# Sums added two steps later, attention's SiLU one step later, and early loads issued by ScalarE

**Profiler page.** The page is one execution under the profiler, slowest core; times in us unless marked ns, Lnnn a source line. Parts: engine busy times, 40 slices in busy tenths (PEclk is TensorE's granted clock), DMA queues, the critical chain, the costliest instruction groups (busy, mean ns, idle before and its releaser), DMA issues.

```text
span 1867.3 us, 29386 instructions
## 1 busy us (share of the span) xinstructions
PE 1629.1 (87%) x6406; PEld 1099.9 (59%) x6406; DVE 1412.2 (76%) x5503; ACT 1119.3 (60%) x2092; POOL 1227.1 (66%) x864
## 2 busy tenths in 40 slices
PE   8788999999999967676675169999999999999998
PEld 4355666666666635454454046666666666666666
DVE  7986777777777639777776497888888888888873
ACT  0155555556666522222222378889889889989984
POOL 3246777777777646888887765666666666666650
PEclk9999999999999987878777679999999999999999
DMA  9997666666666655555556678999999999999981
GB/s 370 419 415 244 175 175 174 174 174 175 177 177 185 195 136 115 118 111 108 113 115 126 136 200 248 255 266 271 269 268 268 267 270 267 267 268 269 274 230 75
DMA packets 148023, 398.67 MB, mean 214 GB/s; under 512 B 20144, under 2 KB 56756, under 8 KB 147974
## 3 DMA queue, kind: packets, MB, share of 16 engines
q1 hardware_dynamic: 89830, 280.18, 43.8%
q0 software_dynamic: 56416, 115.46, 32.8%
q10 hardware_dynamic: 1728, 2.50, 0.4%
HBM read 217.84 MB, written 180.23 MB: 213 GB/s over the span
## 4 chain that ended last, share of the span: by engine, by line
PE 27%; POOL 25%; issue 13%; DMA 11%; DVE 10%; ACT 7%; another core or an unknown queue 4%; SPq 3%; ACTq 0%; DVEq 0%; POOLq 0%
POOL sums_dram L488 9%; DMA out_dram<-cg 8%; PE bank L1361 6%; PE bank L1350 6%; POOL kept L578 6%; PE bank L1246 4%; POOL cg L492 4%; POOL b_rs L484 4%; ACT z L1054 4%; DVE cg L958 3%; PE bank L1178 2%; PE bank L1253 2%; PE bank L1340 2%; SPq L394 1%
## 5 line engine op out<-in xcount | busy, mean ns | idle before, releaser
L1350 PE MATMUL bank<-kept,w 128*128 128x512 f32 x784 | 355.4, 596 | 0.0
L1361 PE MATMUL bank<-w_sb,kept 128*128 128x256 f32 x1568 | 354.3, 379 | 0.0
L578 POOL TENSOR_TENSOR kept<-kept 128x1024 f32<-128x1024 f32 x98 | 232.4, 2371 | 183.4 <-DVE cg L958 183.4
L1361 PEld LDWEIGHTS bank<-w_sb,kept 128*128 128x128 f32 x1568 | 297.9, 190 | 81.9 <-issue 46.4
L488 POOL DMA_INDIRECT sums_dram<-ub,sidx x148 | 244.1, 1649 | 91.3 <-issue 42.3
L1314 PE MATMUL bank<-cg,en 128*128 128x256 f32 x386 | 132.8, 489 | 124.7 <-issue 80.6
L484 POOL TENSOR_TENSOR b_rs<-b_ve,minus_half 128x8 f32<-128x8 f32 x102 | 210.5, 2064 | 28.7 <-DVE b_ve L975 28.7
L1350 PEld LDWEIGHTS bank<-kept,w 128*128 128x128 f32 x784 | 142.6, 192 | 142.3 <-issue 142.3
L1145 ACT ACTIVATE kept<-kept,b_nb,b_rs 128x256 f32<-128x256 f32 x392 | 202.2, 588 | 21.9 <-DVE b_nb L948 21.9
L1246 PE MATMUL bank<-qkv_w,zT 128*128 128x512 f32 x392 | 192.0, 612 | 21.4 <-DVE msg L815 18.0
L1135 ACT ACTIVATE kept<-kept,b_nb,b_rs 128x256 f32<-128x256 f32 x392 | 202.2, 589 | 12.5 <-DVE b_nb L948 12.5
(11 more groups left out here) (172 smaller groups left out, 3260.3 us busy)
## 6 DMA issues: line engine op xcount, KB each, us to landing
sums_dram<-cg SPq DMA_DIRECT2D x196, 512.0 KB
kept<-in_x_dram SPq DMA_DIRECT2D x97, 512.0 KB, 5.7
kept<-sums_dram POOLq DMA_DIRECT2D x97, 512.0 KB, 9.8
cg<-sums_dram SPq DMA_DIRECT2D x97, 512.0 KB, 8.7
out_dram<-cg SPq DMA_DIRECT2D x97, 512.0 KB, 9.8
row_d<-in_dst_dram SPq DMA_DIRECT2D x49, 128.0 KB
row_k<-keys_dram SPq DMA_DIRECT2D x24, 256.0 KB
row_s<-in_src_dram SPq DMA_DIRECT2D x24, 256.0 KB
```

What stands on the lines that cost most here:

```text
L578: pool.tensor_tensor(X1[k.slot(8)], X[k.slot(4)], H[k.slot(2)], ALU.add).then_inc(g_xh, 1)
L1350: ins = pe.matmul(bank[:, 2 + m, :], w01[:, c, m * P:(m + 1) * P], hT[k.slot(2)][:, c * GN:(c + 1) * GN], start=(c == 0), stop=(c == KC - 1))
L1361: ins = pe.matmul(to, rT[k.slot(2)][:, c * GN + j * P:c * GN + (j + 1) * P], w2_sb[:, c, :], start=False, stop=(c == KC - 1), skip_group_c ...
```

**Old kernel.**

| what | us |
|---|---|
| median of three executions (1869.59 to 1871.85) | 1871.58 |
| the profiled execution | 1868.97 |
| its span in the trace | 1867.3 |
| TensorE busy, of the span | 1629.1 |
| VectorE busy | 1412.2 |
| GpSimd busy | 1227.1 |
| ScalarE busy | 1119.3 |

**Computes.**

```python
h  = relu(layernorm(x))
xn = layernorm(h) * ln_g + ln_b
q, k, v = xn @ Wq.T + bq, xn @ Wk.T + bk, xn @ Wv.T + bv
dk = silu(edge_attr @ Wdk.T + bdk)
dv = silu(edge_attr @ Wdv.T + bdv)
attn = silu(sum(q[dst] * k[src] * dk, axis=1)) * cosine_cutoff(edge_weight)
msg  = v[src] * dv * attn[:, None]
agg  = segment_sum(msg, dst)          # 50,000 rows
x    = x + h + agg @ Wo.T + bo
```

**Change tried.** The addition of pair k is issued in GpSimd's step k + 9 instead of k + 7, and its rows wait in one of four buffers instead of two; two of the four are tiles that only the second layer used. The SiLU of the attention of a pair moves on ScalarE from the end of one step to the next step, behind the first eviction of turned rows. Pairs two to five are loaded from ScalarE's queue; before, pairs two and three were loaded from SyncE's queue among the fills, and the later ones behind all fills. ScalarE's loop holds four steps instead of two.

```diff
+SCATTER_LAG = 9
+LOADED = 6
-        UB = [UB4[:, i, :] for i in range(4)]
+        UB = [UB4[:, 2 * i:2 * i + 2, :].rearrange("p a d -> p (a d)") for i in range(2)] + [e[3][:, :] for e in EN]
...
+        def load_pair(eng, k):
+
+            q = k.slot(2)
+            if k.within(EP):
+                if k.past(2):
+
+                    pass_on(eng, (m_D, k.value(-1, 2)))
+                eng.dma_start(aT[q][0:R, :], edge_attr[:, bass.ds(k.value(0, 2 * P), 2 * P)]).then_inc(m_attr[q], 16)
+                if k.past(2):
+
+                    pass_on(eng, (m_eq, k.value(-1)))
+                eng.dma_start(row_d[q][:, :],
+                              dst[bass.ds(k.value(0, 2 * P), 2 * P)].rearrange("(a e) -> a e", a=1)
+                              .broadcast_to([P, 2 * P])).then_inc(m_row[q], 16)
...
             def load_edges(s):
+                if s.past(LOADED):
+                    load_pair(sp, s)
...
             for k in range(2):
-                load_edges(Step(k))
+                load_pair(sp, Step(k))
...
             for i in range(NG):
-                if i in (LOADS_AT, LOADS_AT + 12):
-                    load_edges(Step(2 + (i - LOADS_AT) // 12))
                 sp.dma_start(group(sums0, Step(i)), rows_b).then_inc(s_fill, 16)
...
-                k = p - 7
+                k = p - SCATTER_LAG
                 if 0 <= k < EP:
                     pool.wait_ge(m_UB, k + 1)
...
-                        scatter_add(sums0, sidx[:, 2 * k + i:2 * k + i + 1], UB[2 * (k % 2) + i], last_row, m_sc)
+                        scatter_add(sums0, sidx[:, 2 * k + i:2 * k + i + 1], UB[k % 4][:, i * D:(i + 1) * D], last_row, m_sc)
...
-            for p in range(EP + MESSAGE_STEPS):
+            for p in range(EP + SCATTER_LAG):
...
                 if s.back(4).within(EP):
                     turned(0)
+                k = s.back(5)
+                if k.within(EP):
+                    act.wait_ge(m_at, k.value(1, 2))
+                    if k.past(2):
+                        act.wait_ge(m_aa, k.value(-1))
+                    act.activation(sa[k.slot(2)][:, :], at[k.slot(2)][:, :], ACT.Silu).then_inc(m_sa, 1)
                 k = s.back(7)
                 if k.within(EP):
                     act.wait_ge(m_U, k.value(1))
-                    if k.past(2):
-                        act.wait_ge(m_sc, k.value(-1, 32))
-                    act.activation(UB4[:, 2 * k.slot(2):2 * k.slot(2) + 2, :].rearrange("p a d -> p (a d)"),
-                                   bank[:, 6, :], ACT.Copy).then_inc(m_UB, 1)
+                    if k.past(4):
+                        act.wait_ge(m_sc, k.value(-3, 32))
+                    act.activation(UB[k.slot(4)], bank[:, 6, :], ACT.Copy).then_inc(m_UB, 1)
...
                     silu_d(0)
+                if s.reg is None and 2 <= s.off - 3 < LOADED:
+                    load_pair(act, s.back(3))
...
-                k = s.back(4)
-                if k.within(EP):
-                    act.wait_ge(m_at, k.value(1, 2))
-                    if k.past(2):
-                        act.wait_ge(m_aa, k.value(-1))
-                    act.activation(sa[k.slot(2)][:, :], at[k.slot(2)][:, :], ACT.Silu).then_inc(m_sa, 1)
-
-            run_steps(act, EP, MESSAGE_STEPS, 2, 2, messages)
+
+            run_steps(act, EP, MESSAGE_STEPS, 4, 4, messages)
```

More of the change, by code:

```diff
@@ L31 @@
 HOT_STEP = 6
-LOADS_AT = 72
+LOADED = 6
 CUTOFF = 5.0
@@ L363, in load_edges @@
             def load_edges(s):
-                k = s
-                q = k.slot(2)
-                if k.within(EP):
-                    if k.past(2):
-                        pass_on(sp, (m_D, k.value(-1, 2)))
-                    sp.dma_start(aT[q][0:R, :], edge_attr[:, bass.ds(k.value(0, 2 * P), 2 * P)]
-                                 ).then_inc(m_attr[q], 16)
-                    if k.past(2):
[L374 to L377, removed]
+                if s.past(LOADED):
+                    load_pair(sp, s)
                 k = s.back(LATER)
```

**Outcome.** The kernel now needs 1.2% more time.

The changed kernel takes 1892.32 us (median of four, 1888.64 to 1893.58) against 1870.76 us before (four executions): a ratio of 1.0120, 95% interval 1.0103 to 1.0137, so 21.6 us slower. The pair of traces differs by 24.6 us (spans 1891.9 and 1867.3), a little more than the medians.

What follows compares the result with a forecast made beforehand. Three places with different limits: waits at the start, a steady part with nearly no TensorE slack, and the queue of additions at the end. 1871.6 - 10 + 16 + 4 = 1881.6, rounded to 1881 us, range 1860 to 1894 us.

Steps and rivals of the forecast that it cites:

- All three places of the prediction: Start, steady part and end, between about 110 and 690 us: 10 us gained, 16 us lost, 4 us lost.
- The steady loss: Steps of 11.4 us with TensorE nearly without slack: the moved SiLU costs 0.4 us over 40 steps, 16 us lost.
- this discount: Steady part: projection 0.8 us later, about 0.5 us where ScalarE is late, other waits absorb part; 0.4 us counted.
- The new boundary: Steady part: SiLU after the turned rows' eviction near 272.3, messages near 272.8, projection near 273.35 instead of 272.53.
- The end: Last pair's addition waits for the one before; two more pairs stand in the queue of additions, 4 us lost.
- The start: GpSimd's 12.15 us wait for fills and TensorE's for the fifth pair's attributes both go; 10 us gained.
- The buffers in steady state: Steady part: the two more buffers bring nothing, since GpSimd finds its rows ready.
- The other side: Steady part: later SiLU absorbed, only the start's gain left, 1862 us; faster by over 0.2% was given 0.28.

**Why the prediction was right in direction and too small.**

The prediction was 1881 us (its terms add up to 1881.6) in a range of 1860 to 1894 us: some 10 us slower, where 21.6 us were measured. All three places of the prediction were the right ones; both losses were sized too small, and the gain too large. In the traces, which lie 24.6 us apart, the end was 6.4 us worse than forecast, the steady part 5.2 us worse, and the start gained 2.4 us less.

**The main cause.** The SiLU of the attention, moved behind ScalarE's eviction of turned rows, is the cause of the slowdown. With this move alone, made in the kernel before, the kernel took 1892.19 us, the same as the whole change (1892.32 us); with the SiLU put back and all the rest kept it took 1869.1 us, against 1870.8 to 1871.4 us before. The eviction can't start before TensorE's last transposes of the step have ended, and behind it come the SiLU, the product with the cutoff, the message, and then the projection, which must not overwrite the bank that the message reads. In the traces the projection started on average 2.32 us after those transposes started, against 1.82 us before the change, and 1.63 us in the kernel that has the SiLU in the next step but ahead of the eviction. That kernel took 1865.6 us, so it is the order on ScalarE that costs, not the step in which the SiLU stands.

The Trainium skill, page "PSUM — Partial Sum Buffer", section "Engine vs sequencer instructions", says that ScalarE's queue is strictly first in, first out. The trace agrees: the attention sums of the step stood ready at about 267.6 us, and the SiLU, 0.2 us long, still started at 268.88, behind an eviction that began at 268.41.

**The steady loss: 16 us forecast, 21.2 us measured.** The prediction read a delay of 0.8 us from one boundary between steps, put 0.5 us for steps in which ScalarE is late, and then took off a part as absorbed by other waits: 0.4 us over 40 steps. Measured were 0.49 us over 43 steps. The failed term is this discount, which was estimated and came out too large. The new boundary was forecast nearly right: the projection at 273.35, 2.26 us after the start of the transposes at 271.09, where 2.32 us were measured on average. What was not read is the mean of the old one. Before the change the projection started 1.44 us after the transposes at the boundary that was read, but 1.82 us after them on average over 44 boundaries; at 16 of them it was under 1.5 us, where the SiLU came early, and at 12 over 2.1 us, where ScalarE was late and little was left to lose. After the change it was at least 2.10 us at every boundary: VectorE waited for the SiLU 17.2 us in 31 waits before, and 78.0 us in 43 waits after, once in every step and 1.8 us each. With the 9.6 us that TensorE takes from a projection to the next last transposes, 9.6 + 1.82 gives the old step of 11.44 us and 9.6 + 2.32 the new one of 11.94 us, but for rounding. With the forecast 2.26 us and the old mean the loss would have been 0.44 us over 43 steps, 19 us.

**The end: 4 us forecast, 10.4 us measured.** That the additions are a queue at the end, and that two more pairs stand in it, was right. The price was not worked out. The program makes each pair's addition wait until the one before it has landed, since both may add to the same row, and at the end such a link takes 6.5 us (684.32 - 677.84 before, 708.61 - 702.09 after). Two links are 13 us, less what fits between the last steps. Measured from the last normalization to the second layer's first gather, the end took 36.9 us before, 47.3 us after, 48.8 us with the SiLU put back, and 36.7 us with the SiLU put back and the additions seven steps behind again. With the SiLU put back the two pairs cost 12.1 us (48.8 - 36.7). The mis-sized term is the price of one link.

The Trainium skill, page "DMA: Bandwidth & Descriptors", section "Anatomy of one DMA — SWDGE (gpsimd) path", gives about 2.0 us plus the bytes over 436 GB/s for one transfer from GpSimd. For one chunk of 128 KB an estimate from that page is 2.3 us. The trace has 3.85 us to the landing of a chunk that is added to rows in DRAM, counted from the start of its issue, which takes GpSimd 1.65 us; counted from the end of the issue it is 2.2 us. For the link the whole 3.85 us count, and the measurement decides.

**The start: 10 us forecast, 7.6 us measured.** GpSimd stood 12.15 us until the fills had landed, and TensorE 6.34 us until the fifth pair's attributes had; both waits went. The gain was 9.9 us where the SiLU was put back, and 7.6 us with it moved, since the late SiLU lengthens these steps too. The later additions are needed for it: with ScalarE's loads but additions seven steps behind, and the SiLU put back, only 1.3 us were gained. The 10 us were in part luck. The prediction had VectorE let GpSimd go on some 2 us into the wait; it was 6.4 us (GpSimd idle until 147.26). Against that, the two additions that stood ahead of the power, 3.0 us from 153.63 to 156.63, went too, so the power came 9.4 us earlier. There is a part that the prediction did not see. After its stand TensorE ran the next two groups at half speed, 2.07 and 3.62 us instead of 1.02 and 1.96 us. The granted clock was 0.50 from 154 to 159 us, the lower level of 1.2 GHz, after TensorE had run nothing from 147.8 to 154.1 us; after the change both groups took their usual time.

**The buffers in steady state: nothing forecast, nothing measured.** With the SiLU put back, the four buffers, the lag of nine and ScalarE's loop of four steps gave 11.44 us a step, as before.

**The other side.** The named way to a faster kernel was that the later SiLU is absorbed because ScalarE uses the time to evict. ScalarE waits for the attention sums only 3.0 us in all before the change, in 43 steps, so there was almost nothing to win there. The 1862 us named for that case also left out the loss at the end, which comes with the later additions whatever the SiLU does.

**What to carry to other kernels.**

When a short instruction moves behind another on an engine that works in order, it inherits everything that the other waits for: write down the new cycle from that wait round to itself, add up its rows, and compare the sum with the mean step before, over many steps. One boundary is not enough, as it can be one of the quick ones. And a lag that lets a pipeline start early leaves as many more items to drain at the end: price it with one link of the drain, above all where each link waits for a DMA to land, and compare it with the gain at the start.

**What the runs showed that was not expected.**

- The SiLU in the next step but ahead of the eviction gives 11.25 us a step, and at the end of the step 11.44 us, with the same order of instructions on ScalarE apart from the loop's boundary. TensorE's idle time before the projection, from 162 to 634 us, is 9.6 us against 17.0 us. Only one execution of each was traced, and the medians differ by 3.5 us where these steps would give 8 us. The cause was not tried.
- At the end a pair of dependent additions, of 128 rows of 1 KB each, takes 6.5 us, of which GpSimd's issue is 3.4 us and the rest the landing of the second chunk and the release of the next pair.
